# Scores over 64 rows without zero fills, and two start-up loads on another queue, in an attention and expert kernel

## The chip, the cores and the metric

The kernel runs on one core of one Trainium2 chip. The metric is the device time of one execution in microseconds, lower is better. The kernel before has a median of 407.23 us over three runs.

## The reference, cut to what matters

For each of 4 batches of 256 tokens with 256 channels, all in float32, a gated recurrence (forward and backward scan) makes `hid1` from the inputs. Attention with 16 heads of 16 channels follows, then a second gated form of the result, then 64 experts with a router, of which 6 count per token, and a shared expert.

```python
qkv = query @ Wqkv.T + bqkv
...
scores = jnp.einsum('bhqd,bhkd->bhqk', q, k) * HD ** 0.5
attn = jax.nn.softmax(scores, axis=-1)
out = jnp.einsum('bhqk,bhkd->bhqd', attn, v)
...
return out @ Wproj.T + bproj
```

## The kernel before, in words

**Layout.** Channels lie on partitions, in two chunks of 128 (`KC`); tokens run along the free dimension. All engines are programmed by hand, each with its own list of instructions and semaphore waits, in the order in which the code stands.

**Scores.** To get float32 accuracy out of single-pass matmuls, `q` and `k` are split into a high and a low part, `qk_hi` (ACT, L497) and `qk_lo` (DVE, L774). Each head then needs hi x hi, hi x lo, lo x hi and lo x lo, 16 channels each. `load_stack` (L315) builds this with DMAs: for half of the heads of a batch, 16 transfers in all per batch, it stacks four "roles" of 16 rows each onto partitions 0 to 63 (`STACK`) of `q_st` and `k_st`, so that one matmul adds the four products. The tiles have three slots (`SLOTS`), each for 8 heads; FFN weights use the third slot later as `t_hi` and `t_lo`.

**Two passes.** `scores` (L1142) computes the scores for the row maxima, two matmuls of 256 columns a head, over partitions 0 to 95 (`MAXROW`). DVE takes the maximum (L798), PE turns it (L1150), ACT and DVE negate and split it, and `load_rows` (L323) writes it as rows 96 and 97 of `q_st`, against two rows of ones in `k_st`. `shifted_scores` (L1161) computes scores minus maximum, over all 128 partitions, two matmuls a head, and ACT exponentiates (L513). `values` (L1174) multiplies with `v`, 16 matmuls of 32 columns for four heads. The partitions that hold neither stack nor maximum or ones (64 to 95 and 98 to 127) must be zero: at the start SP fills them, and the ones, by five DMAs from the small tiles `zeros` and `ones` (L280), after DVE has set those (L677, L678). PE waits for all five (`ld_ones`) before its first scores.

**The start.** SP issues, in this order, `vec` (L269) and `cond_sb` (L270), the inputs `f_sb` (L264) and `x_sb` (L267) of batch 0, the projection weights, batch 1's inputs, the `v` bias, the five fills, then both half stacks of batch 0, and only then the inputs of batches 2 and 3 with the later weights. ACT begins with a table load (L460) and waits for `vec` and `cond_sb`; DVE sums `cond_sb` (L703), and with ACT's results makes the decay factors (L713). Then DVE clips batch 0's inputs (L689 to L700, among them L693), ACT exponentiates (L476), POOL makes products (L395 to L400), DVE scans (L733), adds (L746) and bounds (L749) them.

**Order around the change.** PE interleaves the scores of a batch with the shifted scores and values of the one before and with projections (L1131, L1205), gate products (L1216) and transposes (L1184, L1194, L1225). DVE interleaves maxima with the scans of the next batches. After batch 3 comes the expert loop: 68 units, each with six matmuls of 512 columns up (L1260 to L1262) and six down (L1271 to L1273).

Of the kernel before, what the change touches and what calls it, by code (L numbers as in the profile page):

```python
# [17 lines left out]
P = 128  # L18
B, S, C = 4, 256, 256
# [3 lines left out]
HB = H // KC  # L23
# [9 lines left out]
TD = 64  # L33
ROLE = 4
STACK = ROLE * HD
MAXROW = 96
FULL = P
HT = 512
SCALE = float(HD) ** 0.5
SLOTS = 3  # L40
# [5 lines left out]
F32 = mybir.dt.float32  # L46
# [11 lines left out]
def bass_adaln_attn_ffn(nc, xT, fT, cond, vecs, w_in, w_out, gate_w, bv, gate_bias, tiles, out):  # L58
# [3 lines left out]
    with ExitStack() as ctx:  # L62
        def sb(name, shape, dt=F32):
            return ctx.enter_context(nc.sbuf_tensor(name, shape, dt))
# [9 lines left out]
        vec = sb("vec", [P, NVEC])  # L74
        cond_sb = sb("cond_sb", [P, B, TD])
# [31 lines left out]
        qk_lo = sb("qk_lo", [P, 2, KC, S], F32R)  # L107
        v_aug = sb("v_aug", [P, 2, QT, H, 32])
        ones = sb("ones", [2 * SHARED * B, S])
        zeros = sb("zeros", [MAXROW - STACK, S])  # L110
        q_st = sb("q_st", [P, SLOTS, HB, S], F32R)
        k_st = sb("k_st", [P, SLOTS, HB, S], F32R)
        mx = sb("mx", [P, 2, H, QT])
# [52 lines left out]
        ld_vec, ld_w, ld_gate = sem("ld_vec"), sem("ld_w"), sem("ld_gate")  # L166
        ones_ready, ld_ones = sem("ones_ready"), sem("ld_ones")
# [30 lines left out]
        def slot(b, half):  # L198
            return (KC * b + half) % SLOTS
# [8 lines left out]
        def bank_t(n):  # L208
            return ps[:, 2 + n % 2, :].rearrange("p (t q) -> p t q", t=QT)
# [6 lines left out]
        for b in range(B):  # L216
            nxt, last = b + 1 < B, b > 0
# [44 lines left out]
        def _(sp):  # L262
# [3 lines left out]
            def load_x(b):  # L266
                sp.dma_start(x_sb[:, :, tok(b)], xT[:, :, tok(b)]).then_inc(ld_x[b], 16)  # L267

            sp.dma_start(vec[:], vecs).then_inc(ld_vec, 16)  # L269
            sp.dma_start(cond_sb[:], cond.partition_broadcast(P)).then_inc(ld_vec, 16)  # L270
            load_f(0)
            load_x(0)
            sp.dma_start(wi[:], w_in).then_inc(ld_w, 16)
            load_f(1)
            load_x(1)
            sp.dma_start(bvb[:], bv.partition_broadcast(P)).then_inc(ld_w, 16)
            sp.wait_ge(ones_ready, 2)
            for st, r0, r1, src in ((q_st, STACK, MAXROW, zeros), (k_st, STACK, MAXROW, zeros), (k_st, MAXROW, MAXROW + 2, ones),
                                      (q_st, MAXROW + 2, FULL, zeros), (k_st, MAXROW + 2, FULL, zeros)):
                sp.dma_start(st[r0:r1].rearrange("p n h s -> p (n h) s").bitcast(F32),  # L280
                             src[0:r1 - r0].unsqueeze(1).broadcast_to([r1 - r0, SLOTS * HB, S])).then_inc(ld_ones, 16)

            def load_raw(t, k):

# [21 lines left out]
            def load_stack(b, half):  # L306

                n = slot(b, half)
                if turn(b, half) > 1:
                    sp.wait_ge(t_ready, HB * (KC * b + half - SLOTS + 1))  # L310
                for w in range(2):
                    for m, (part, ready) in enumerate(((qk_hi, qk_hi_ready), (qk_lo, qk_lo_ready))):
                        sp.wait_ge(ready, 4 * b + 2 * w + half + 1)
                        for role in ((m, m + 2), (2 * m, 2 * m + 1))[w]:
                            sp.dma_start((q_st, k_st)[w][role * HD:(role + 1) * HD, n].bitcast(F32),  # L315
                                         part[:, w, half].bitcast(F32)).then_inc(ld_stack[n], 16)

            def load_rows(b, half):

                for n, (src, ready) in enumerate(((nmax_hi, nmax_hi_ready), (nmax_lo, nmax_lo_ready))):  # L320
                    sp.wait_ge(ready, KC * b + half + 1)
                    dst = q_st[MAXROW + n:MAXROW + n + 1, slot(b, half)]
                    sp.dma_start(dst.rearrange("p h (t q) -> p (h t) q", t=QT).bitcast(F32),  # L323
                                 src[:, half, :].bitcast(F32)).then_inc(ld_rows[slot(b, half)], 16)

            load_stack(0, 0)
            load_stack(0, 1)
            load_f(2)
            load_x(2)
            sp.dma_start(wo[:], w_out).then_inc(ld_w, 16)  # L330
            load_f(3)
            load_x(3)
# [31 lines left out]
            with sp.Fori(0, (NT - HEAD - RING) // RING) as i:  # L364
                for k in range(RING):
                    n = RING * i + HEAD + RING + k
# [90 lines left out]
        @block.scalar  # L457
        def _(sc):
            a = nc.scalar
            a.preload_act_table_set("natural_log_exp_and_others")  # L460
            sc.wait_ge(ld_vec, 32)
            for n, v in enumerate((V_W1, V_W2)):
# [198 lines left out]
            with sc.Fori(0, (UNITS - 2 - HEAD) // RING) as i:  # L661
                for k in range(RING):
                    n = RING * i + HEAD + k
# [9 lines left out]
        def _(dve):  # L673
            v = nc.vector
            TT = v.tensor_tensor

            v.memset(ones[:], 1.0).then_inc(ones_ready, 1)  # L677
            v.memset(zeros[:], 0.0).then_inc(ones_ready, 1)  # L678
            v.memset(v_aug[:, :, :, :, HD:32], 1.0).then_inc(dve_const, 1)
            v.memset(gsum[:, :, G:G + 4], NONE).then_inc(dve_const, 1)  # L680
            v.memset(masked[:, :, E:E + 2], NONE).then_inc(dve_const, 1)
# [435 lines left out]
        def _(pe):  # L1117
            mm = nc.tensor.matmul
# [35 lines left out]
            def shifted_scores(b, h):  # L1154
                n = H * b + h
                if h % HB == 0:
                    pe.wait_ge(ld_rows[slot(b, h // HB)], 32 * turn(b, h // HB))
                if n >= 2:
                    pe.wait_ge(prob_ready, n - 1)
                for kt in range(QT):  # L1160
                    last = mm(bank_t(n)[:, kt], k_st[:, slot(b, h // HB), h % HB, kt * P:(kt + 1) * P],  # L1161
                              q_st[:, slot(b, h // HB), h % HB, :], start=True, stop=True)
                last.then_inc(t_ready, 1)

            def values(b, grp):
# [64 lines left out]
                project(0, name)  # L1230
            pe.wait_ge(ident_ready, 1)
            pe.wait_ge(dve_const, 1)
            pe.wait_ge(ld_ones, 80)
            def second_half(b):

                for h in range(HB):
# [102 lines left out]
            with pe.Fori(0, (NT - HEAD) // RING) as i:  # L1339
                for k in range(RING):  # L1340
                    n = RING * i + HEAD + k
# [10 lines left out]
            with pe.Fori(0, (NT - 2 - RING) // RING) as i:  # L1352
                for k in range(RING):
                    n = RING * i + NT + 2 + RING + k
# [49 lines left out]
```

## Time and profile before

| what | us |
|---|---|
| median of three runs | 407.23 |
| lowest and highest run | 405.05 and 407.5 |
| the profiled execution | 407.5 |
| its span, first to last instruction | 405.7 |
| mean granted TensorE clock in the span | 0.897 |

PE is TensorE's matmuls, PEld its weight loads, DVE VectorE, ACT ScalarE, POOL GpSimd, SP the engine that issues the DMAs here (SPq is its sequencer). A row of the timeline gives the start, the time it took, the engine, the line, the operation, what it writes and reads, and how often; in square brackets stands idle time of the engine before it and what ended that. Rows that follow each other on one engine and line are merged. The chain is the work that ended last, traced back from the last instruction.

### The profile page before, as it was taken

To read this page: it belongs to the slowest core of one execution; us is meant where nothing else is said; L and a number is where in the kernel's file an instruction comes from. 1 tells how busy PE (TensorE), PEld (TensorE's weight loads), DVE (VectorE), ACT (ScalarE), POOL (GpSimd) and SP (SyncE) were. 2 spreads that over 40 slices of the span, in tenths; PEclk is the share of its full clock that TensorE was granted. 3 is DMA by queue.
4 is the path that set the end of the run, shared out by engine and by line. 5 is a ranking of instruction groups with operands and counts; after the bars stand their busy time and mean duration, and the time that the engine had idled before them with its cause. 6 is when DMAs were issued, how large, how long until landed. Compare 5 with 4: busy or idle time off the path is not lost.

```text
span 405.7 us, 6025 instructions
## 1 busy us (share of the span) xinstructions
PE 318.1 (78%) x1552; PEld 243.8 (60%) x1552; DVE 323.4 (80%) x623; ACT 201.5 (50%) x373; POOL 129.6 (32%) x117
## 2 busy tenths in 40 slices
PE   0071369577964897877897897999999999999994
PEld 0050247345743584555575676888888788888882
DVE  6969997995689477886467997888888988888883
ACT  4112125334552246466455555656656666666651
POOL 3428443316161002001222333334334334334331
PEclk9995559958866798996899999999999999999999
DMA  6999607812480077310443555465656565656631
GB/s 192 183 182 156 149 2 89 111 13 46 60 106 2 2 104 94 93 35 7 144 142 120 160 165 186 145 197 190 195 181 193 175 199 193 196 184 187 195 140 52
DMA packets 37620, 52.37 MB, mean 129 GB/s; under 512 B 5248, under 2 KB 19424, under 8 KB 37600
## 3 DMA queue, kind: packets, MB, share of 16 engines
q1 hardware_dynamic: 37600, 52.13, 52.2%
q8 instruction: 9, 0.15, 0.2%
q14 instruction: 11, 0.09, 0.1%
HBM read 39.16 MB, written 1.33 MB: 100 GB/s over the span
## 4 chain that ended last, share of the span: by engine, by line
PE 55%; DVE 29%; issue 7%; ACT 5%; POOL 2%; DMA 1%; DVEq 0%; ACTq 0%; SPq 0%; POOLq 0%
PE ps L1260 7%; PE ps L1262 6%; PE ps L1271 6%; PE ps L1261 6%; PE ps L1272 6%; PE ps L1273 6%; DVE scan L733 6%; DVE mx L798 5%; PE ps L1131 5%; PE ps L1174 4%; PE ps L1142 2%; DVE q_st L951 2%; DVE scan L1055 2%; PE ps L1161 2%; DVE den L746 2%
## 5 line engine op out<-in xcount | busy, mean ns | idle before, releaser
L448 POOL TENSOR_TENSOR scan<-scan 128x512 f32<-128x512 f32 x68 | 73.2, 1076 | 137.7 <-ACT scan L576 135.9
L1060 DVE TENSOR_TENSOR qk_lo<-scan,qk_hi 128x512 fp32r<-128x512 f32 x68 | 69.3, 1018 | 30.7 <-ACT qk_hi L583 30.7
L576 ACT ACTIVATE scan<-ps 128x512 f32<-128x512 f32 x68 | 40.7, 598 | 49.1 <-PE ps L1262 48.9
L1142 PE MATMUL ps<-k_st,q_st 96*128 96x256 f32 x128 | 35.1, 390 | 32.5 <-DVE mx L798 20.5
L1271 PE MATMUL ps<-qk_hi,k_st 128*128 128x512 f32 x136 | 54.4, 400 | 4.5 <-DVE qk_lo L1060 4.3
L1260 PE MATMUL ps<-hid_hi,k_st 128*128 128x512 f32 x136 | 54.0, 397 | 2.0 <-DVE q_st L951 2.0
L569 ACT ACTIVATE k_st<-clip 128x512 fp32r<-128x512 f32 x68 | 42.8, 631 | 24.4 <-PE ps L1273 24.4
L1262 PE MATMUL ps<-hid_hi,q_st 128*128 128x512 f32 x136 | 53.8, 396 | 0.0
L513 ACT ACTIVATE prob<-ps 128x512 f32<-128x512 f32 x64 | 36.7, 593 | 34.4 <-PE ps L1161 33.9
L1261 PE MATMUL ps<-hid_lo,k_st 128*128 128x512 f32 x136 | 53.4, 393 | 0.0
L1272 PE MATMUL ps<-qk_lo,k_st 128*128 128x512 f32 x136 | 53.3, 392 | 0.0
L1273 PE MATMUL ps<-qk_hi,q_st 128*128 128x512 f32 x136 | 53.2, 391 | 0.0
L1142 PEld LDWEIGHTS ps<-k_st,q_st 96*128 96x128 f32 x128 | 24.7, 252 | 42.7 <-DVE mx L798 27.9
L951 DVE TENSOR_TENSOR q_st<-clip,k_st 128x512 fp32r<-128x512 f32 x68 | 48.6, 716 | 1.7 <-ACT k_st L569 1.7
L798 DVE TENSOR_REDUCE mx<-ps 128x2 f32<-128x512 f32 x64 | 42.6, 679 | 6.0 <-PE ps L1142 4.7
L1055 DVE TENSOR_TENSOR scan<-scan,ex 128x512 f32<-128x512 f32 x68 | 46.1, 679 | 0.2 <-DVE o_tok L818 0.2
L583 ACT ACTIVATE qk_hi<-scan 128x512 fp32r<-128x512 f32 x68 | 42.4, 624 | 2.8 <-DVE scan L1055 2.6
L1161 PE MATMUL ps<-q_st,k_st 128*128 128x256 f32 x128 | 32.5, 349 | 5.4 <-ACT prob L513 4.9
L1131 PE MATMUL ps<-hid,wi 128*128 128x256 f32 x64 | 20.9, 489 | 19.8 <-DVE hid L766 19.8
L1271 PEld LDWEIGHTS ps<-qk_hi,k_st 128*128 128x128 f32 x136 | 25.5, 188 | 14.5 <-DVE qk_lo L1060 8.2
L1260 PEld LDWEIGHTS ps<-hid_hi,k_st 128*128 128x128 f32 x136 | 25.5, 188 | 9.0 <-DVE q_st L951 3.5
L1161 PEld LDWEIGHTS ps<-q_st,k_st 128*128 128x128 f32 x128 | 23.8, 225 | 10.8 <-ACT prob L513 6.6
(117 smaller groups left out, 455.6 us busy)
## 6 DMA issues: line engine op xcount, KB each, us to landing
clip<-in_tiles SPq DMA_DIRECT2D x68, 256.0 KB, 3.0
ex<-gates SPq DMA_DIRECT2D x136, 128.0 KB, 2.9
q_st<-qk_hi SPq DMA_DIRECT2D x16, 128.0 KB, 3.9
q_st<-qk_lo SPq DMA_DIRECT2D x16, 128.0 KB, 4.6
k_st<-qk_hi SPq DMA_DIRECT2D x16, 128.0 KB, 5.3
k_st<-qk_lo SPq DMA_DIRECT2D x16, 128.0 KB, 6.0
f_sb<-in_fT SPq DMA_DIRECT2D x4, 256.0 KB, 8.6
x_sb<-in_xT SPq DMA_DIRECT2D x4, 256.0 KB, 9.3
```

What stands on the lines that cost most here:

```text
L448: g.tensor_tensor(sq[:, k], relu[:, k], relu[:, k], ALU.mult).then_inc(sq_ready, 1)
L798: v.tensor_reduce(mx[:, b % 2, h], bank_s(n), AX_X, ALU.max).then_inc(max_ready, 1)
L951: TT(t_lo[:, k], raw[:, k], t_hi[:, k].bitcast(F32), ALU.subtract).then_inc(t_lo_ready, 1)
L1060: TT(act_lo[:, k], act[:, k], act_hi[:, k].bitcast(F32), ALU.subtract).then_inc(act_lo_ready, 1)
L1142: last = mm(bank_s(n)[:, qt], q_st[0:MAXROW, slot(b, h // HB), h % HB, qt * P:(qt + 1) * P], k_st[0:MAXROW, slot(b, h // HB), h % HB, :], ...
L1161: last = mm(bank_t(n)[:, kt], k_st[:, slot(b, h // HB), h % HB, kt * P:(kt + 1) * P], q_st[:, slot(b, h // HB), h % HB, :], start=True, st ...
L1260: mm(bank_h(k), w_hi, x_hi, start=(c == 0), stop=False)
L1261: mm(bank_h(k), w_hi, x_lo, start=False, stop=False)
L1262: last = mm(bank_h(k), w_lo, x_hi, start=False, stop=(c == KC - 1))
L1271: mm(acc, w_hi, act_hi[:, k], start=first, stop=False, skip_group_check=True)
L1272: mm(acc, w_hi, act_lo[:, k], start=False, stop=False, skip_group_check=True)
L1273: last = mm(acc, w_lo, act_hi[:, k], start=False, stop=final, skip_group_check=True)
```

## The change

`MAXROW` becomes 64, so the maximum and the ones move to rows 64 and 65. The matmuls of `scores` run over 64 partitions and those of `shifted_scores` over 66. The tile `zeros`, its memset and the four fills with zeros are gone; the fill with ones stays. The loads of `vec` and `cond_sb` are issued by ACT ahead of its table load instead of by SP. SP issues batch 2's inputs between the two half stacks of batch 0 instead of behind both.

```diff
-MAXROW = 96
-FULL = P
+MAXROW = STACK
...
-        zeros = sb("zeros", [MAXROW - STACK, S])
...
-            sp.dma_start(vec[:], vecs).then_inc(ld_vec, 16)
-            sp.dma_start(cond_sb[:], cond.partition_broadcast(P)).then_inc(ld_vec, 16)
             load_f(0)
             load_x(0)
...
-            sp.wait_ge(ones_ready, 2)
-            for st, r0, r1, src in ((q_st, STACK, MAXROW, zeros), (k_st, STACK, MAXROW, zeros), (k_st, MAXROW, MAXROW + 2, ones),
-                                      (q_st, MAXROW + 2, FULL, zeros), (k_st, MAXROW + 2, FULL, zeros)):
-                sp.dma_start(st[r0:r1].rearrange("p n h s -> p (n h) s").bitcast(F32),
-                             src[0:r1 - r0].unsqueeze(1).broadcast_to([r1 - r0, SLOTS * HB, S])).then_inc(ld_ones, 16)
+            sp.wait_ge(ones_ready, 1)
+            sp.dma_start(k_st[MAXROW:MAXROW + 2].rearrange("p n h s -> p (n h) s").bitcast(F32),
+                         ones[0:2].unsqueeze(1).broadcast_to([2, SLOTS * HB, S])).then_inc(ld_ones, 16)
...
             load_stack(0, 0)
-            load_stack(0, 1)
             load_f(2)
             load_x(2)
+            load_stack(0, 1)
...
         def _(sc):
             a = nc.scalar
+            sc.dma_start(vec[:], vecs).then_inc(ld_vec, 16)
+            sc.dma_start(cond_sb[:], cond.partition_broadcast(P)).then_inc(ld_vec, 16)
             a.preload_act_table_set("natural_log_exp_and_others")
...
-            v.memset(zeros[:], 0.0).then_inc(ones_ready, 1)
...
-                    last = mm(bank_t(n)[:, kt], k_st[:, slot(b, h // HB), h % HB, kt * P:(kt + 1) * P],
-                              q_st[:, slot(b, h // HB), h % HB, :], start=True, stop=True)
+                    last = mm(bank_t(n)[:, kt], k_st[0:MAXROW + 2, slot(b, h // HB), h % HB, kt * P:(kt + 1) * P],
+                              q_st[0:MAXROW + 2, slot(b, h // HB), h % HB, :], start=True, stop=True)
...
-            pe.wait_ge(ld_ones, 80)
+            pe.wait_ge(ld_ones, 16)
```

## Rows read from the trace of the kernel before

**Rows 1.** The page: the chain that ended last, share of the span by engine.

```profile
PE 55%; DVE 29%; issue 7%; ACT 5%; POOL 2%; DMA 1%; DVEq 0%; ACTq 0%; SPq 0%; POOLq 0%
```

**Rows 2.** Windows: us, busy time of PE, PEld, DVE, ACT, POOL, clock, DMA share, GB/s.

```profile
5.00:30.00 25.00, 8.03 (x24) 6.33 (x24) 21.02 (x42) 5.76 (x11) 9.85 (x7) 1.00 1.06 202
...
45.00:57.00 12.00, 5.30 (x15) 3.53 (x15) 11.82 (x25) 1.83 (x5) 3.19 (x3) 0.50 0.13 43
```

**Rows 3.** Timeline of SP, first 40 us.

```profile
1.65 0.69 SPq L264 DMA_DIRECT2D f_sb<-in_fT  x1
...
12.43 3.76 SPq L280 DMA_DIRECT2D k_st<-zeros  x1
```

**Rows 4.** DMA issues by line: count, size of each.

```profile
q_st<-zeros SPq DMA_DIRECT2D x1, 768.0 KB
```

**Rows 5.** Timeline of PE, 37 to 42 us.

```profile
37.34 1.20 PE L1142 MATMUL ps<-k_st,q_st 96*128 96x256 f32 x4 [9.50 <-DMA k_st<-qk_lo]
```

**Rows 6.** The chain in order of time, 28 to 48 us: start, us, what.

```profile
32.28 1.33 POOL ekv L395
...
38.24 1.16 DVE scan L733 x2
...
42.85 0.60 DVE mx L798
```

**Rows 7.** Timeline of DVE, two operations that took long.

```profile
40.12 1.68 DVE L746 TENSOR_TENSOR den<-scan 128x512 f32<-128x512 f32 x1 [0.71 <-issue]
...
112.15 1.37 DVE L749 TENSOR_SCALAR den<-den 128x512 f32<-128x512 f32 x1
```

**Rows 8.** Timeline of all engines, first 6 us.

```profile
0.74 1.28 ACT L460 ACT_TABLE_LOAD   x1 [0.74 <-PEq L1397]
...
4.25 0.42 DVE L703 TENSOR_REDUCE tsum<-cond_sb 128x4 f32<-128x256 f32 x1 [1.75 <-DMA cond_sb<-in_cond]
...
5.63 0.60 DVE L713 TENSOR_SCALAR ps<-thalf,dbase 128x4 f32<-128x4 f32 x4
```

**Rows 9.** Timeline of SP and PE; the landing times of transfers to k_st up to 70 us.

```profile
33.39 1.40 SPq L315 DMA_DIRECT2D k_st<-qk_lo  x2
...
54.88 1.20 PE L1142 MATMUL ps<-k_st,q_st 96*128 96x256 f32 x4
...
DMA to landing us min/median/max: 5.3/7.3/10.0
```

**Rows 10.** PE's groups by form, 57 to 200 us: busy us, mean ns; idle before.

```profile
L1161 PE MATMUL ps<-q_st,k_st 128*128 128x256 f32 x128 | 32.5, 349 | 5.4 <-ACT prob L513 4.9
L1142 PE MATMUL ps<-k_st,q_st 96*128 96x256 f32 x108 | 28.0, 373 | 13.3 <-DVE mx L798 10.8 <-DMA k_st<-qk_lo 2.2
```

**Rows 11.** The chain in order of time, 87 to 178 us: start, us, what.

```profile
91.11 1.15 PE ps L1142 x4
...
100.00 3.11 PE ps L1131 x8
...
134.58 1.87 PE ps L1174 x16
...
143.24 0.48 PE ps L1142 x4
...
167.67 1.00 PE ps L1174 x16
168.68 0.80 PE ps L1142 x4
...
175.79 1.73 PE ps L1205 x8
```

**Rows 12.** Windows, columns as in rows 2.

```profile
110.50:114.00 3.50, 1.64 (x20) 0.85 (x20) 3.06 (x5) 2.34 (x6) 2.30 (x2) 0.98 0.21 52
82.50:86.00 3.50, 2.52 (x10) 1.86 (x8) 3.47 (x7) 1.19 (x2) 0.00 (x0) 0.50 0.00 0
163.00:166.50 3.50, 2.42 (x14) 1.61 (x12) 3.50 (x15) 2.62 (x5) 0.00 (x0) 1.00 0.11 12
```

## The prediction, made before the changed kernel was run

> **What bounds the kernel now.** I read the page first, for the chain of work that ended last: 55% of it is PE, 29% DVE, and DMA holds 1% [rows 1]. So traffic taken from the DMA queues pays only where an engine on the chain waits for it. From about 212 us on the kernel is the expert loop, which the change leaves alone. What it can touch lies before.
>
> Then the windows. From 5 to 30 us the DMA engines are loaded without a pause (share 1.06, 202 GB/s), from 45 to 57 us nearly idle (0.13) [rows 2]. SP's timeline says with what: the last zero fill of L280 is on the queue from 12.43 to 16.19 us [rows 3], and behind it comes the first stack transfer. The fills are twice 768 KB and twice 720 KB (30 rows in place of 32), 2976 KB, the largest item of that time [rows 4].
>
> Does anybody wait for them? PE sat idle for 9.5 us before its first scores because of the last stack transfer, which queues behind the fills [rows 5]. That looks like the prize, but the chain does not pass there. Between 32 and 43 us it goes through POOL's products of batch 1, DVE's scans, and DVE's first maximum at 42.85 [rows 6]. The first scores ran from 37.34 to 38.54 [rows 5], so they lay ready for over 4 us before DVE, which works in program order, came to them. If they come 5 us sooner they lie ready for 9 us.
>
> **The change part by part.**
>
> Zero fills and the `zeros` memset. Removed are four of five L280 transfers, some 15 us of traffic at 202 GB/s, and one short DVE memset in a time in which DVE then idles 1.75 us for `cond_sb` anyway [rows 8]. What hides the fills is the 4 us of DVE's own work ahead of its first maximum; were that gone, up to 5 us of PE's wait would be gained, now it is 0. The other end: four DVE instructions of the first 45 us are stretched by about 1.0 us each, as L746 at 40.12 (1.68 us, where the whole group's usual is about 0.7). If DMA traffic did that, its removal gives up to 4.0 us. But L749 takes 1.37 us at 112.15 too [rows 7], in a window with a DMA share of only 0.21 [rows 12]; what the stretched ones share is a POOL operation that has just begun, and POOL's work stays. I take 0 and keep -4.0 for the range.
>
> `vec` and `cond_sb` from SP to ACT. Everything on SP up to its first wait comes 0.91 us sooner (the first `f_sb` at 0.74 in place of 1.65) [rows 3]. None of it is on the chain: DVE starts `clips(0)` only after the decay products of L713 at 5.63 us, and these hang on `cond_sb`, which let L703 start at 4.25 [rows 8]. Behind the two issues on ACT stands the table load, 1.28 us, which moves from 0.74 to about 1.65 and ends at 2.93, still before 4.25 [rows 8]; ACT's first activation waits for the same transfer. But `cond_sb` now shares the engines with `f_sb`, issued in the same moment and not after it. At best it lands as now (0). At worst it waits for all 256 KB of `f_sb`, at 202 GB/s [rows 2] 1.3 us. I take +0.3, nearer to 0 because the two would be served side by side and `cond_sb` is half as large. No queue but SP's and ACT's is crossed.
>
> `f_sb` and `x_sb` of batch 2 ahead of the second half stack. Each issue holds SP for about 0.6 us, so the eight transfers of that half are 1.2 us late, unless the emptier queue gives it back. The last is issued at 34.8; the slowest `k_st` transfer took 10.0 us with the fills in its way: 34.8 + 1.2 + 10.0 = 46.0 us, and PE first needs that half at 54.88 [rows 9]. Cost 0, with 8 us of cover. Batch 2's input is wanted later still, so an earlier landing gains 0. What else is behind on SP (`wo`, batch 3, the gate weights) is pushed by nothing.
>
> Scores over 64 rows instead of 96, shifted scores over 66 instead of 128. Rows don't buy time: over the attention the 128-row line took 349 ns a matmul and the 96-row line 373 [rows 10]. So the direct gain is 0. Two side costs are possible, and no row shows either at 64 rows.
>
> First, the shape of the array. Where L1142 stands between two groups of 32-column matmuls (L1174), four of them hold 0.80 us of the chain; followed by L1161 they hold 0.48 [rows 11]. Two changes of shape thus cost 0.32 us, 0.16 each. If 64 rows are a shape of their own, each change between L1142 and a 128-row line costs anew. In TensorE's order there are 74 changes between L1142 and another line; those beside L1174 are paid already, and most others fall where PE waits for a maximum. On the chain I count 12 new ones: after L1142's pieces at 57.4, 87.9, 133.1, 166.9 and 174.8, before the one at 161.1, and on both sides of those at 62.2, 99.3 and 143.2. 12 x 0.16 = 1.9 us; the one end is 0, the other, all 74, would be 11.8. I take 1.0, since twelve of them have no cover but the price is known for columns only. The Trainium skill (TensorEngine Tiling, Tiling Modes) says that changing the tiling mode, and not just the tile, drains the engine. By it this term is the 1.9 us, without it 0.
>
> Second, the clock. TensorE has the lower level (0.50, which is 1.2 GHz) from 82.5 to 86 us, where its matmuls are these scores with idle time between them, and the full 2.4 GHz from 163 to 166.5 with much the same busy time (2.52 and 2.42 us of 3.5) [rows 12]. So the stretches with scores are not far from losing the full clock. If matmuls over half the array don't hold it up as the wider ones did, full stretches of batch 3 fall. The price, from rows at either level: from 166.9 to 170.5 the chain has L1174 x16 twice at about 1.0 (against 1.87 at the lower level) and two groups of four L1142 (0.80 against 1.15) [rows 11]: 1.7 + 0.7 = 2.4 us. At 175.8 it has L1205 x8 at 1.73, where L1131 x8, the same shape, took 3.11 at the lower clock [rows 11]: 1.4. Together 3.8; the other end is 0, as narrower matmuls can't be counted as more. I take the middle, 1.9. The Trainium skill (TensorE: Matmul & The Clock Gate, What's actually happening) says that the gate is set by how busy the PE has recently been. Taken by busy time, which the rows of the array don't change, the term is 0. No row here separates the two.
>
> **The sum.** The profiled execution took 407.5 us, 405.7 of it span and 1.8 around it, 0.3 above the median of the three runs, 407.2. From the median: 0 (fills) + 0.3 (start) + 0 (order of loads) + 1.0 (shape) + 1.9 (clock) = 410.4 us.
>
> **The rivals.**
>
> A: clock unmoved. 407.2 + 0.3 and 0 to 1.0 for the shape, so about 408. For it: durations don't follow rows [rows 10], and a gate by busy time sees no change. Against: rows 12 put these stretches near the edge.
>
> B: the clock loses more. Both stretches of batch 3 fall (3.8), one of batch 2 like the dearer of them falls too (2.4), and all 12 changes cost 0.16 (1.9): 407.2 + 0.3 + 8.1 = 415.6. It decides from the point where the run of L1142 and L1161 from 160 to 166 us no longer keeps the full clock. Against: L1131, L1205 and L1174 stand beside the scores and keep all 128 rows.
>
> C: faster. The DMA traffic did stretch the DVE operations (4.0), and with them goes the 0.7 us for which DVE idled before L746 [rows 7]: 407.2 - 4.7 = 402.5. For it: the fills fill just that stretch. Against: the stretched L749 outside it.
>
> **How the numbers follow.** Forecast (part of shape and clock): 0.47, its own range 408.5 to 413.5. A: 0.25. B: 0.20. C: 0.08. A measurement of this kernel tells about 1% from no change, so the limits are 403.1 and 411.3. Slower: 0.18 of the forecast's 0.47, and B: 0.38. Faster: C, 0.08. Within 1%: the rest, 0.54. The range 405.0 to 415.5 holds A, the forecast and the lower half of B; left out are C and B's upper half.
>
> **What would show it.** DVE's first maximum still at 42 to 44 us although PE's wait for `k_st` has shrunk by 5 us: the fills were hidden. If it comes at 40 or sooner, C is right. L703 at 4.5 in place of 4.25: the start term. From a last L1142 to the next L1161 more time than from one L1142 to the next: the shape term. A granted clock of 0.5 between 163 and 180 us, with L1174 x16 near 1.87 there: the clock term; full as before, A. The expert loop must keep its length; if it changes, something that I have not seen is at work and the prediction is wrong in kind.

## The result and the profile after

| | median us | runs | ratio to the kernel before |
|---|---|---|---|
| before, in the same session | 406.53 | 405.05 to 407.5 | |
| changed | 422.77 | 420.14 to 424.99 | 1.040 [1.033, 1.047] |

The change costs 4.0%, 16 us. A trace shows one execution, and executions of one kernel differ by up to 2% with the granted clock, so the time of the traced one stands in a table at the end of the experiments; for the changed kernel it is 424.84 us. The page of the changed kernel, its clock row and its chain by engine, and from the costliest groups the two kinds of scores (busy us, mean ns, idle before them):

```profile
PEclk9995559658955796558589999899999999999999
...
PE 58%; DVE 26%; issue 6%; ACT 5%; POOL 2%; DMA 1%; DVEq 0%; ACTq 0%; POOLq 0%
...
L1137 PE MATMUL ps<-k_st,q_st 64*128 64x256 f32 x128 | 38.2, 419 | 26.0 <-DVE mx L793 16.0
...
L1156 PE MATMUL ps<-q_st,k_st 66*128 66x256 f32 x128 | 38.9, 408 | 5.2 <-ACT prob L509 5.0
```

The same row of the kernel before:

```profile
PEclk9995559958866798996899999999999999999999
```

PE's share of the chain rose from 55% to 58% and DVE's fell from 29% to 26% [rows 1]. The lines moved up by five: L1142 is now L1137, L1161 is L1156. In the clock rows a digit is a 40th of the span, 10.6 us after and 10.1 before. Digits 16 to 18, where batch 3 lies, read 6, 5, 5 after and 8, 9, 9 before.

The start, timeline of all engines:

```profile
0.74 0.69 SPq L262 DMA_DIRECT2D f_sb<-in_fT  x1
...
1.16 0.45 ACTq L455 DMA_DIRECT2D cond_sb<-in_cond  x1
...
1.64 1.28 ACT L456 ACT_TABLE_LOAD   x1 [1.64 <-PEq L1392]
...
6.22 0.42 DVE L698 TENSOR_REDUCE tsum<-cond_sb 128x4 f32<-128x256 f32 x1 [3.98 <-DMA cond_sb<-in_cond]
```

SP starts 0.91 us sooner, as the prediction had it, but the sum over `cond_sb` starts at 6.22 in place of 4.25 [rows 8]. That is 1.97 us late, where I had put 0.3.

PE's first scores, and DVE's next to its first maximum:

```profile
37.42 1.19 PE L1137 MATMUL ps<-k_st,q_st 64*128 64x256 f32 x4 [7.79 <-DMA k_st<-qk_lo]
```

```profile
41.78 1.68 DVE L741 TENSOR_TENSOR den<-scan 128x512 f32<-128x512 f32 x1 [0.70 <-issue]
...
44.44 0.68 DVE L793 TENSOR_REDUCE mx<-ps 128x2 f32<-128x512 f32 x1
```

The fills are gone, and the addition after the scans still takes 1.68 us, to the hundredth what it took before, and idles 0.70 us ahead of it for 0.71 [rows 7]. The first maximum stands on the chain at 44.52, 1.7 us later than before [rows 6], no more than the start's 1.97. The scores lie ready for 5.8 us. So nothing of the fills' traffic was on the path, and the fills aren't what stretches DVE. (The DMA engines are as full from 40 to 42 us after as before, with shares of 1.16 and 1.15, so these lines don't say whether other traffic does.)

Now batch 3, the chain in order of time (start, us, what):

```profile
153.54 0.24 PE ps L1156 x2
...
166.55 0.43 PE ps L1156 x2
166.98 0.43 PE ps L1137 x2
...
170.03 0.72 PE ps L1156 x2
170.75 0.74 PE ps L1137 x2
...
174.60 1.87 PE ps L1169 x16
176.47 1.15 PE ps L1137 x4
```

From 165 to 171.5 us PE alone carries the chain, with shifted scores and scores by turns. In the kernel before, the chain of the same stretch passes mostly through DVE's maxima:

```profile
162.53 0.60 DVE mx L798
...
163.40 0.60 DVE mx L798
...
164.30 0.60 DVE mx L798
```

They come 0.87 to 0.90 us apart, and PE is done with a head in less. After, a pair (the two matmuls of one head in one of the two lines) takes 0.24 us at full clock where no change of shape precedes it (153.54), and 0.43 where one does (166.55 to 169.56): 0.19 for a change. At the lower clock such a pair takes 0.72. The windows of both kernels there (us, busy PE, PEld, DVE, ACT, POOL, clock, DMA share, GB/s), first after, then before:

```profile
164.00:168.00 4.00, 4.00 (x22) 2.35 (x14) 2.43 (x6) 2.08 (x5) 0.00 (x0) 0.70 0.90 97
...
172.00:176.00 4.00, 3.85 (x24) 2.11 (x23) 1.85 (x5) 1.39 (x3) 0.00 (x0) 0.50 0.06 16
176.00:180.00 4.00, 3.50 (x29) 1.54 (x21) 1.96 (x10) 0.77 (x2) 0.00 (x0) 0.50 0.79 250
```

```profile
164.00:168.00 4.00, 2.89 (x23) 2.23 (x27) 3.19 (x13) 2.31 (x5) 0.00 (x0) 1.00 0.01 1
...
172.00:176.00 4.00, 3.34 (x23) 2.70 (x22) 3.68 (x12) 2.09 (x4) 0.00 (x0) 1.00 0.28 97
176.00:180.00 4.00, 3.66 (x29) 2.65 (x31) 2.51 (x7) 2.89 (x8) 0.00 (x0) 1.00 0.00 0
```

In the first two windows PE is busier after than before, in the third nearly as busy (3.50 for 3.66 us), and yet it has 1.2 GHz in most of the first and all of the others, where before it had 2.4 GHz. That is the main place of the loss, and the experiments ask why. To compare them I read three times from each trace: DVE's first maximum of batch 3, that of the batch's second half, and PE's first expert matmul.

### The profile page after: what moved, and what is told of

The parts are those of the page before. It is cut to its first block, busy times and chain, and to the rows that moved or that the text cites. A ratio compares the mean times of both kernels' runs of the same rounds, so it can differ in the third digit from the quotient of the medians.

```text
span 423.0 us, 6020 instructions
## 1 busy us (share of the span) xinstructions
PE 342.7 (81%) x1552; PEld 255.9 (61%) x1552; DVE 323.0 (76%) x622; ACT 201.6 (48%) x373; POOL 129.4 (31%) x117
## 4 chain that ended last, share of the span: by engine, by line
PE 58%; DVE 26%; issue 6%; ACT 5%; POOL 2%; DMA 1%; DVEq 0%; ACTq 0%; POOLq 0%
PE ps L1255 6%; PE ps L1257 6%; DVE scan L728 6%; PE ps L1256 6%; PE ps L1266 6%; PE ps L1267 6%; PE ps L1268 6%; PE ps L1169 4%; DVE mx L793 4%; PE ps L1126 4%; PE ps L1137 4%; PE ps L1156 3%; DVE q_st L946 2%; DVE scan L1050 2%; PE ps L1200 2%
## 5 line engine op out<-in xcount | busy, mean ns | idle before, releaser
L1137 PE MATMUL ps<-k_st,q_st 64*128 64x256 f32 x128 | 38.2, 419 | 26.0 <-DVE mx L793 16.0
L1255 PE MATMUL ps<-hid_hi,k_st 128*128 128x512 f32 x136 | 55.1, 405 | 2.0 <-DVE q_st L946 2.0
L1257 PE MATMUL ps<-hid_hi,q_st 128*128 128x512 f32 x136 | 54.7, 402 | 0.0
L1256 PE MATMUL ps<-hid_lo,k_st 128*128 128x512 f32 x136 | 54.4, 400 | 0.0
L1137 PEld LDWEIGHTS ps<-k_st,q_st 64*128 64x128 f32 x128 | 26.2, 269 | 39.8 <-DVE mx L793 22.1
L1156 PE MATMUL ps<-q_st,k_st 66*128 66x256 f32 x128 | 38.9, 408 | 5.2 <-ACT prob L509 5.0
L1156 PEld LDWEIGHTS ps<-q_st,k_st 66*128 66x128 f32 x128 | 25.6, 248 | 15.4 <-ACT prob L509 6.8
```

Source lines behind the costliest of these rows:

```text
L1137: last = mm(bank_s(n)[:, qt], q_st[0:MAXROW, slot(b, h // HB), h % HB, qt * P:(qt + 1) * P], k_st[0:MAXROW, slot(b, h // HB), h % HB, :], ...
L1156: last = mm(bank_t(n)[:, kt], k_st[0:MAXROW + 2, slot(b, h // HB), h % HB, kt * P:(kt + 1) * P], q_st[0:MAXROW + 2, slot(b, h // HB), h % ...
L1255: mm(bank_h(k), w_hi, x_hi, start=(c == 0), stop=False)
L1256: mm(bank_h(k), w_hi, x_lo, start=False, stop=False)
L1257: last = mm(bank_h(k), w_lo, x_hi, start=False, stop=(c == KC - 1))
```

## The experiments

Kernels that were measured together share the runs of the kernel before. Its medians lay between 405.7 and 407.0 us, and each ratio is to the runs measured with it. A run is called by its first letter.

**The start. a_start_on_sp**: the changed kernel with `vec` and `cond_sb` on SP again.

```diff
+            sp.dma_start(vec[:], vecs).then_inc(ld_vec, 16)
+            sp.dma_start(cond_sb[:], cond.partition_broadcast(P)).then_inc(ld_vec, 16)
             load_f(0)
...
-            sc.dma_start(vec[:], vecs).then_inc(ld_vec, 16)
-            sc.dma_start(cond_sb[:], cond.partition_broadcast(P)).then_inc(ld_vec, 16)
```

> The changed kernel with one part undone: vec and cond_sb are issued by SP again, ahead of the inputs. In the changed kernel L698 (the sum over cond_sb) started at 6.21 us in place of 4.25. Theory 'sharing': cond_sb landed late because f_sb was issued in the same moment; back in front of it, the sum starts at 4.2 to 4.3 us and the time falls by 1.5 to 2.5 us from 422.8. Rival 'absorbed': the 2 us are taken up again by waits further on; the sum starts at 4.3 us but the time falls by less than 0.7 us.

Measured 419.13 us (418.68 to 423.74), ratio 1.031 [1.026, 1.035]. Three quarters of the loss remain, so the start is the smaller part. The gain, 3.6 us by the medians, is more than either expectation had, and the sum over `cond_sb` starts at 4.86 us, not at 4.2 to 4.3. DVE's first maximum starts at 43.07 in this trace, and at 42.77 in the kernel before: with the old order at the start and no fills with zeros, nothing is gained.

**b_start_on_act**: the kernel before with this edit alone, the other way round.

> The kernel before with one part of the change alone: vec and cond_sb are issued by ACT ahead of its table load. Theory 'sharing': the sum over cond_sb starts at 6.0 to 6.4 us (4.25 before) and the time is 1.5 to 2.5 us over the kernel before. Rival 'it takes the rest of the change': with the old row counts the delay is absorbed, and the time is within 0.7 us of before. If the sum starts at 4.5 or sooner, the delay needs the missing fills, and 'sharing' is wrong.

Measured 407.86 us (407.02 to 409.25), ratio 1.0029 [1.0008, 1.0050]: 1.2 us, between the two expectations. DVE's sum over `cond_sb` in its timeline:

```profile
6.49 0.42 DVE L703 TENSOR_REDUCE tsum<-cond_sb 128x4 f32<-128x256 f32 x1 [3.98 <-DMA cond_sb<-in_cond]
```

The transfer is as late with the fills in place as without. In the changed kernel the same edit makes 1.0306 into 1.040, some 4 us, though the intervals touch.

**h_inputs_wait**: b, and SP waits for both transfers before it issues `f_sb`.

```diff
+            sp.wait_ge(ld_vec, 32)
             load_f(0)
```

> The kernel before with vec and cond_sb issued by ACT, and SP's first f_sb held back until both have landed: nothing shares the engines with them. Theory 'sharing': cond_sb then lands about 3.0 us after its issue, so the sum over it starts at 4.2 to 4.9 us. Rival 'the other queue': a transfer issued by ACT takes longer by itself, and the sum still starts at 6 us or later. The inputs come later, so the whole kernel may be slower; only the start is read.

Measured 410.27 us in its one run. The timeline of DVE:

```profile
4.17 0.42 DVE L704 TENSOR_REDUCE tsum<-cond_sb 128x4 f32<-128x256 f32 x1 [1.67 <-DMA cond_sb<-in_cond]
```

With nothing beside it, the transfer from ACT lands at 4.17, as early as from SP [rows 8]. So ACT's queue isn't slow; what costs 2 us is that `f_sb` is under way at the same time.

**The fills and the order of loads. e_shift_98_rows**: the kernel before without the two upper fills, and the shifted scores over 98 rows.

```diff
-            for st, r0, r1, src in ((q_st, STACK, MAXROW, zeros), (k_st, STACK, MAXROW, zeros), (k_st, MAXROW, MAXROW + 2, ones),
-                                      (q_st, MAXROW + 2, FULL, zeros), (k_st, MAXROW + 2, FULL, zeros)):
+            for st, r0, r1, src in ((q_st, STACK, MAXROW, zeros), (k_st, STACK, MAXROW, zeros), (k_st, MAXROW, MAXROW + 2, ones)):
...
-                    last = mm(bank_t(n)[:, kt], k_st[:, slot(b, h // HB), h % HB, kt * P:(kt + 1) * P],
-                              q_st[:, slot(b, h // HB), h % HB, :], start=True, stop=True)
+                    last = mm(bank_t(n)[:, kt], k_st[0:MAXROW + 2, slot(b, h // HB), h % HB, kt * P:(kt + 1) * P],
+                              q_st[0:MAXROW + 2, slot(b, h // HB), h % HB, :], start=True, stop=True)
```

> The kernel before with the shifted scores over 98 rows in place of 128, and so without the two fills of rows 98 to 127; scores stay at 96 rows, start and order of loads as before. No half-height shape. Theory 'clock by rows': the lower row count weighs a little, so the granted clock falls a little below the 0.897 of before and the time lies 0.5 to 4 us above it, below the 5.9 us of 65 and 67 rows. Rival 'two levels only, half the array counts, three quarters don't': 407.0 plus or minus 0.7 and a clock of 0.89 to 0.90. 'Fills matter' would be a time at least 1 us below before.

Measured 407.02 us (404.61 to 408.24), ratio 1.0005 [0.998, 1.003], clock 0.897 as before. Half of the fill traffic and 30 rows of the shifted scores are worth nothing either way.

**k_order_only**: the kernel before with `load_stack(0, 1)` behind batch 2's inputs.

> The kernel before with only the order of the loads changed: f_sb and x_sb of batch 2 between the two half stacks of batch 0. By all theories 407 plus or minus 0.7, since the second half stack is wanted 8 us after it lands and batch 2's inputs later still. More than 1 us either way would be an effect that nothing here has named.

Measured 405.94 us (404.96 to 407.04), ratio 1.0002 [0.9985, 1.0019]: nothing.

**The rows. c_65_rows**: a, with one more row. The scores run over 65 rows and the shifted ones over 67; row 64 is set to zero by two small fills.

```diff
-MAXROW = STACK
+MAXROW = STACK + 1
...
+            for st in (q_st, k_st):
+                sp.dma_start(st[STACK:MAXROW].rearrange("p n h s -> p (n h) s").bitcast(F32),
+                             zeros[:].unsqueeze(1).broadcast_to([1, SLOTS * HB, S])).then_inc(ld_ones, 16)
```

> The changed kernel with vec and cond_sb on SP, and with the scores over 65 rows in place of 64 (row 64 of both tiles is filled with zeros by two small DMAs, maximum and ones stand in rows 65 and 66, the shifted scores run over 67 rows). The array works as little as at 64 rows, but 65 rows no longer fit a half-height shape. To be set beside the run with the start loads on SP. Theory 'shape': the price is the change of shape between L1137's and L1156's line; two matmuls of a line then take 0.24 us of the chain at the full clock where they took 0.43, and most of the 14 us go: the time comes to 405 to 411. Theory 'clock by rows': the fewer rows alone take the clock away; the pace at the full clock is 0.24 but the granted clock stays near 0.85 and at 0.5 over most of batch 3, and the time stays above 414.

Measured 412.9 us (412.56 to 413.69), ratio 1.016 [1.011, 1.020]. One row more takes 6.2 us off a, and what is left over the kernel before is 5.9. That lies between the two expectations: the price of the changes is gone, and a good part of the lower clock stays. Its chain in batch 3, where the clock is at the lower level:

```profile
162.64 0.43 PE ps L1161 x2
163.07 0.43 PE ps L1142 x2
163.49 0.43 PE ps L1161 x2
```

And a's, at the same level:

```profile
167.81 0.72 PE ps L1156 x2
168.53 0.72 PE ps L1137 x2
169.25 0.72 PE ps L1156 x2
```

So a change between 64 and 66 rows costs 0.72 - 0.43 = 0.29 us a group at the lower clock, and one between 65 and 67 nothing. The clock of c in batch 3:

```profile
169.00:173.00 4.00, 4.00 (x26) 2.51 (x26) 1.57 (x3) 1.25 (x3) 0.00 (x0) 0.50 0.17 61
...
177.00:181.00 4.00, 3.35 (x22) 2.64 (x21) 3.70 (x11) 2.50 (x5) 0.00 (x0) 1.00 0.02 4
```

It returns between these windows, at 175: later than in the kernel before (162) and sooner than in a's trace (185).

**d_before_scores64 and m_before_scores65**: the kernel before with all fills, the shifted scores over all 128 rows, and only the rows of the scores cut, to 64 and to 65.

```diff
-                    last = mm(bank_s(n)[:, qt], q_st[0:MAXROW, slot(b, h // HB), h % HB, qt * P:(qt + 1) * P],
-                              k_st[0:MAXROW, slot(b, h // HB), h % HB, :], start=True, stop=True)
+                    last = mm(bank_s(n)[:, qt], q_st[0:STACK, slot(b, h // HB), h % HB, qt * P:(qt + 1) * P],
+                              k_st[0:STACK, slot(b, h // HB), h % HB, :], start=True, stop=True)
```

(m has `STACK + 1` here.)

> The kernel before, fills and all, with one edit: the scores' matmuls read only rows 0 to 63 (rows 64 to 95 hold zeros, so nothing of the result is left out). The shifted scores keep all 128 rows. Theory 'shape': the changes of shape cost the same as in the changed kernel, 0.43 us for two matmuls at the full clock, and the time is 412 to 422. Theory 'clock by rows': only a part of the rows is gone (96 to 64 here, the 128 stay), so the time rises by no more than a third of the 14 us, to 408 to 411, and the pace at the full clock stays at 0.24.

> The kernel before with one edit: the scores' matmuls read rows 0 to 64 in place of 0 to 95 (rows 64 to 95 hold zeros, nothing of the result is left out); the shifted scores keep 128 rows. It differs by one row from the run with 64 rows in the kernel before (411 to 420 us). Theory 'shape': with 65 rows the array keeps its full-height shape, two matmuls take 0.24 us of the chain at the full clock, and the time falls back to 406 to 410. Rival 'rows': 65 rows are as good as 64, so this run costs the same as that one, above 411.

Measured: d 418.91 us, with three runs at 417.94 to 419.88 and one at 411.41; m 410.57 (405.81 to 410.77), ratio 1.007 [1.004, 1.011]. m's lowest two, 405.81 and 406.19, had a clock of 0.897, its six from 410.56 on one of 0.890. By the medians the last row is worth 8.3 us, but d's lowest run is only 0.6 us above m's highest, so the size is loose. The cause is the half-height shape with what hangs on it, since no fill and no transfer differs: in d's trace the first lower stretch of batch 3 lasts from 165 to 182 us, in m's from 158 to 165, almost as in the kernel before. So what m loses isn't what c loses: its trace is 3.1 us longer than that of the kernel before, 2.0 of it ahead of the first maximum of batch 3 and 1.6 in the expert loop. The chain of d at the lower clock has the same price as a's:

```profile
168.77 0.72 PE ps L1161 x2
```

**f_pairs_64 and g_pairs_before**: in the loop over a first half, scores and shifted scores are issued two heads at a time, which halves the changes there; f from a, g the same in the kernel before, as control.

```diff
-                    if b > 0:
+                    if b > 0 and h % 2 == 0:
                         shifted_scores(b - 1, HB + h)
-                    if h + 2 < HB:
+                        shifted_scores(b - 1, HB + h + 1)
+                    if h % 2 == 0 and h + 2 < HB:
                         scores(b, h + 2)
+                        scores(b, h + 3)
```

> The changed kernel with the start loads on SP (419.1 us), and in the loop over the first eight heads two heads of shifted scores, then two of scores, in place of one and one: the same matmuls with half of the changes of shape in that loop (7 fewer in each of batches 1 to 3 by the order). Theory 'shape': each change that is on the path is worth 0.19 us at the full clock and 0.29 at the lower one, as two matmuls take 0.43 and 0.72 us of the chain where 0.24 and 0.43 are usual; batch 3, where PE sets the pace, gives back about 2 us, and more if its clock recovers, so 413 to 418. Rival 'only the clock by rows matters': no gain from fewer changes, 418.5 to 420.

> Control of the run with pairs: the same new order of heads in the kernel before, where both lines have the full-height shape. Theory 'shape': no change of shape is saved, so the order alone gives 407.0 plus or minus 1. If the order alone gives 2 us or more, what the pairs give the changed kernel is not the shape.

Measured: f 423.15 us (421.52 to 424.3), ratio 1.041 [1.037, 1.045]; g 405.87 (404.52 to 406.44), ratio 1.000 [0.998, 1.002]. The expectation for f missed. Its chain in batch 3:

```profile
165.46 1.15 PE ps L1137 x4
166.61 1.15 PE ps L1156 x4
```

Four in 1.15 are 4 x 0.213 + 0.29: the change costs per group as in a, half as many of them stand there, and the batch's first half is 1.4 us shorter (13.6 for 15.0). But the clock stayed at the lower level from 159 to 190 us, in a's trace from 161 to 185, and took more than that back. So fewer changes alone don't bring the clock back.

**o_shift_64**: a, with the shifted scores over rows 0 to 63 too. It leaves out that the maximum is subtracted. Scores and shifted scores then have one shape.

```diff
-                    last = mm(bank_t(n)[:, kt], k_st[0:MAXROW + 2, slot(b, h // HB), h % HB, kt * P:(kt + 1) * P],
-                              q_st[0:MAXROW + 2, slot(b, h // HB), h % HB, :], start=True, stop=True)
+                    last = mm(bank_t(n)[:, kt], k_st[0:STACK, slot(b, h // HB), h % HB, kt * P:(kt + 1) * P],
+                              q_st[0:STACK, slot(b, h // HB), h % HB, :], start=True, stop=True)
```

> The changed kernel with the start on SP and the shifted scores over rows 0 to 63 as well: the two rows with the maximum and the ones are left out of the product, so the maximum isn't subtracted; all instructions and waits stay. Scores and shifted scores then have one shape. Theory (the changes of shape cost 0.19 and 0.29 us each and, through them, keep the lower clock): a head's two pairs of matmuls take 0.43 us at full clock and 0.85 us at the lower, and the time is that of 65 and 67 rows or less, 407 to 413 us, with the full clock back by 176 us. Rival (half-height matmuls don't hold the clock up, whatever stands beside them): no pitch of 0.72, but the clock stays at 0.50 over batch 3 until 185 us or longer, and the time is 414 to 418 us.

Measured 416.85 us (416.15 to 419.29), ratio 1.026 [1.021, 1.032]: the rival, not my theory. Its chain and its windows:

```profile
161.83 0.43 PE ps L1156 x2
162.27 0.25 PE ps L1137 x2
...
178.04 0.85 PE ps L1156 x4
```

```profile
169.00:173.00 4.00, 4.00 (x31) 2.05 (x34) 1.85 (x5) 0.98 (x2) 0.00 (x0) 0.50 0.46 147
...
177.00:181.00 4.00, 4.00 (x17) 3.44 (x18) 2.55 (x8) 1.68 (x3) 0.00 (x0) 0.50 0.01 4
```

The price of the changes is gone (0.25 for a pair, 0.85 for four at the lower clock), and the first half of batch 3 is as short as in the kernel before, 11.1 us. Yet the lower clock, which ends at 162, is back at 165 and stays until 186 us, as in a. In c the full clock was back at 175. o has a row or three fewer than c, and it still pays for changes of shape beside the lines over 128 rows; which of the two keeps its clock down, this pair doesn't say.

**The clock. i_filler_before**: the kernel before with idle matmuls in the head loops of batches 0 to 2, whose result nobody reads.

```diff
+            def filler(b, count):
+                if b > 0:
+                    pe.wait_ge(o_raw_ready, 4 * (b - 1) + 2)
+                for _ in range(count):
+                    mm(ps[:, 4 if b > 0 else 2, 0:256], wi[:, 0, 0:P], wi[:, 0, 0:256], start=True, stop=True)
...
                         scores(b, h + 2)
+                        if b + 1 < B:
+                            filler(b, (3, 2, 2)[b])
```

> The kernel before with idle matmuls: in the loop over the first eight heads of batches 0 to 2, where PE waits for DVE's maxima, PE multiplies a part of the weights (128 rows, 256 columns, into a PSUM bank that nobody reads then) three times after each head of batch 0 and twice in batches 1 and 2. Nothing reads it. Theory 'the clock is set by what PE does': the granted clock is full from about 48 us on in these loops, the projection L1131 x8 behind batch 0 takes 1.7 us in place of 3.4, L1174 x16 at 134 us takes 1.0 in place of 1.9; the time falls by 3 to 8 us to 399 to 404. Rival 'the added work sits on the path': the maxima come later by up to 0.7 us a head and the time rises above 409.

Measured 403.74 us (401.04 to 404.6), ratio 0.993 [0.991, 0.996], mean clock 0.943 in place of 0.897. The clock is a lever of this kernel, and this version beats both. A part of the expectation missed: the projection behind the first heads still ran at the lower level, with the idle work ahead of it:

```profile
58.65 3.15 PE ps L1131 x8
```

**l_filler_65**: the same in c.

> Scores over 65 rows, shifted scores over 67, start on SP, and the idle full-height matmuls in the head loops of batches 0 to 2 that took the kernel before from 406 to 403.7 us. Theory (what the fewer rows cost beside the shape is the granted clock alone): with PE kept busy the two kernels meet, 403.5 to 407 us, the clock at 0.92 or more in the span. Rival (the fewer rows cost something else, or the clock in batch 3, where no idle matmul stands, falls by itself): only the 2.8 us gained in the kernel before are gained here, 409 to 411 us, and batch 3 has the lower clock as before, 0.50 from 157 to 175 us.

Measured 410.45 us (406.03 to 412.32), ratio 1.008 [1.005, 1.012]. The rival holds: c gains 2.5 us by them, about what the kernel before gains, and they don't meet. Windows of l, then of i, at the same point of batch 3:

```profile
157.00:161.00 4.00, 4.00 (x28) 2.58 (x27) 2.10 (x4) 1.48 (x4) 0.18 (x1) 0.50 1.16 118
161.00:165.00 4.00, 4.00 (x19) 3.90 (x19) 3.93 (x16) 2.83 (x6) 0.00 (x0) 0.50 0.18 19
```

```profile
157.00:161.00 4.00, 3.69 (x22) 2.88 (x20) 3.47 (x13) 3.04 (x7) 0.00 (x0) 0.90 0.71 77
161.00:165.00 4.00, 3.10 (x30) 2.09 (x30) 3.07 (x9) 2.15 (x5) 0.00 (x0) 1.00 0.01 2
```

With 65 and 67 rows PE works without a pause at the lower level; with 96 and 128 it pauses and has the full one for all but the first part of a window.

**j_filler_64 and n_filler_64_low**: the same in a, in j with all 128 rows, in n with `wi[0:STACK, ...]` on both sides.

> The same idle matmuls in the changed kernel with the start loads on SP (419.1 us). Theory 'clock': batches 0 to 2 gain their full clock as in the kernel before, 3 to 8 us; batch 3, where PE sets the pace and no idle matmuls are put in, keeps the lower clock from 160 to 185 us, so the time comes to 411 to 416, still above the kernel before. Rival 'the clock is not the cause': full clock in batches 0 to 2 and yet no gain over 1 us.

> The changed kernel with the start on SP and the same idle matmuls, now over rows 0 to 63, so that they add no change of shape (with full-height ones it took 432.98 us). Theory (those full-height idle matmuls cost by their changes of shape): 14 to 17 us of that are gone, and the time is 416 to 420 us; if half-height matmuls do hold the clock up, it returns in batches 1 and 2 and the time is 412 to 416. Rival (the idle matmuls cost by their own length at the lower clock, 0.29 us each on the path): 426 us or more, with the clock at 0.50 in most of 80 to 110 us.

Measured: j 432.98 us (430.51 to 439.21), ratio 1.062 [1.058, 1.066]; n 439.02 (438.67 to 439.28), ratio 1.080 [1.076, 1.084]. Both expectations missed. The traces are of runs at 439.21 us, j's longest, its others being at 430.5 to 433.9, and at 439.28. A head of batch 1 on j's chain, then on n's:

```profile
82.54 2.00 PE ps L1233 x4
84.55 0.43 PE ps L1156 x2
84.97 0.72 PE ps L1137 x2
```

```profile
86.25 1.71 PE ps L1233 x4
87.96 0.72 PE ps L1156 x2
88.68 0.72 PE ps L1137 x2
```

Both heads take 3.15 us. The changes are equally many: in j the idle matmuls share the shape of the shifted scores, in n that of the scores, and either way two groups of a head carry 0.29. So what I had blamed after j, more changes, was wrong; what costs is the idle matmuls themselves, two in 1.71 us at the lower clock, 0.85 each where I had reckoned with 0.29. In batch 1 that level held from 77 to 108 us in j and from 81 to 112 in n, with PE busy almost without a pause. In i, with the same order of work and the scores over 96 and 128 rows, the clock was at full from 62 to 96.

Batch 0, where no shifted scores stand in the loop, sets j and n apart. The same window of j, then of n:

```profile
48.00:52.00 4.00, 4.00 (x19) 2.75 (x17) 3.96 (x8) 0.00 (x0) 0.88 (x1) 1.00 0.01 1
```

```profile
48.00:52.00 4.00, 4.00 (x13) 3.19 (x11) 3.32 (x6) 0.00 (x0) 1.25 (x1) 0.50 0.01 3
```

The scores have 64 rows in both, and PE is busy for all of the 4 us in both. With the idle matmuls over 128 rows the clock is at full, with the same ones over 64 at the lower level, and it stays there until 67 us. j has more changes of shape in this loop, n none, so it isn't the changes that keep the clock down here; it is the rows.

**The traces side by side.** Milestones of batch 3, in us:

| kernel | rows of scores, shifted | traced run | first maximum | to second half | to first expert matmul | lower level in this time |
|---|---|---|---|---|---|---|
| before | 96, 128 | 407.5 | 157.0 | 10.7 | 39.3 | 158 to 162, 182 to 189, 192 to 196 |
| i, with idle matmuls | 96, 128 | 403.48 | 153.0 | 10.6 | 39.2 | 154 to 158, 178 to 185, 188 to 192 |
| m | 65, 128 | 410.62 | 159.0 | 11.5 | 38.8 | 158 to 165, 185 to 193 |
| d | 64, 128 | 419.87 | 163.1 | 13.5 | 44.0 | 165 to 182, 195 to 203 |
| c | 65, 67 | 412.99 | 158.0 | 11.9 | 43.8 | 157 to 175, 188 to 202 |
| l, with idle matmuls | 65, 67 | 410.08 | 155.1 | 11.9 | 43.7 | 154 to 172, 185 to 199 |
| a | 64, 66 | 423.74 | 162.1 | 15.0 | 48.4 | 161 to 185, 194 to 212 |
| o | 64, 64 | 417.1 | 157.6 | 11.1 | 48.4 | 158 to 162, 165 to 186, 192 to 206 |
| changed | 64, 66 | 424.84 | 160.8 | 12.7 | 49.5 | 159 to 166, 170 to 190, 197 to 214 |

The way from the first maximum to the experts is 39, 44 or 48 us and more. It grows as the rows get fewer and the lower level lasts longer, and idle matmuls in the batches before don't change it (i, l). In k, which leaves the rows alone, it is 37.6, so steps under 2 us mean nothing. That a and o both have 48.4 doesn't show that the changes between the two kinds of scores are free: a's trace is of its longest run, 4.6 us over its median, with a clock of 0.844 where its other runs have 0.859 to 0.863. Every kernel has a further lower stretch ahead of the experts, some 10 us in the kernel before, 14 in c and o, 17 in a and the changed kernel, so part of the loss lies there, behind the scores of batch 3.

## Why the prediction was wrong, point by point

**The fills and the order of loads, 0 and 0**: right, and for the reason given. e, k, a's first maximum (43.07 for 42.77) and the changed kernel's show it. Rival C, that the fills stretch DVE, is refuted by the 1.68 us of L741, which takes as long without them.

**The start, +0.3**: the mechanism, `cond_sb` beside `f_sb`, was right (h), its size wrong. The trace shows 1.97 us where I had a worst case of 1.3, taken as 256 KB at the mean rate. In the kernel before it is worth 1.2 us (b), so even the worst case was not far off there; in the changed one some 4, with touching intervals. Why it is dearer there isn't shown; a and the changed kernel have the lower level over different stretches of batch 3.

**The shape, +1.0**: 64 rows are a shape of their own, and a change costs 0.19 us at full clock and 0.29 at the lower one, near the 0.16 that I had taken from the columns. The part that failed is the count. I counted 12 changes on the chain of the kernel before and called the others covered by PE's wait for maxima. In batch 3 a head's matmuls then took less than DVE's maximum; with two changes a head they take 0.86 us at full clock, just DVE's pace, and 1.44 at the lower, where PE becomes the bound: the first half takes 12.7 us in the changed kernel's trace and 15.0 in a's, in place of 10.7. The Trainium skill (TensorEngine Tiling, Tiling Modes) says that changing the tiling mode drains the engine; the chain agrees in that a change costs 0.19 or 0.29 us. With my count of 12 that gives 2.3 to 3.5 us.

**The clock, +1.9**: this is the step that failed most. I saw that full stretches of batch 3 might fall, priced two of them at 3.8 together and took the middle between that and 0. Shape and clock were 2.9 us in my sum; a against the kernel before measured 12.1. Measured from c against the kernel before, without any price of a shape, it is 5.9 us with 65 rows, and from o, where only the changes between the two kinds of scores are gone, 10 us (ratio 1.026) with 64, less what o still pays beside the 128-row lines. The direction was right, but I priced only parts of the chain between 166.9 and 177.5 us, whereas in the changed kernel the lower level lasted to 190 and came again from 197 to 214, and in the kernel before it was gone from 162 to 182. The Trainium skill (TensorE: Matmul & The Clock Gate, What's actually happening) says that the gate goes by how busy the PE has recently been. Here the measurement differs: with PE busy for 4.00 of 4.00 us from 48 to 52, j had the full clock with its idle matmuls over 128 rows and n the lower one with the same over 64. The kernel before has such a window too (88 to 92 us, 4.00 of 4.00 at 0.50), so a busy window alone shows nothing; it is the pair that does.

**Together**: by the ratios the 16.2 us are some 3.8 for the start (changed against a), 1.7 for the changes of shape between scores (a against o, intervals overlapping), 4.3 for 64 in place of 65 and 67 rows (o against c, with o's changes beside the lines over 128 rows in it) and 6.4 for 65 in place of 96 and 128 (c against before). Rival B named this mechanism and its turning point, "the run of L1142 and L1161 from 160 to 166 us no longer keeps the full clock", and the trace shows much of that; but its 415.6 was built from the same short list of stretches. The limit of the range, 415.5, was thus no bound of the two unknown costs.

**What would show it**: L703 near 4.5 (it came at 6.2), the longer pitch, and a clock of 0.5 between 163 and 180 with L1174 at 1.87 were the right places to look; the last two came true. The expert loop didn't quite keep its length: from the first expert matmul to the end of the span it is 212.7 us for 209.4. The first of them runs at the lower level, which lasts to 214 us. But g and k, which leave all rows as they were, have 211.0 too, so that half of it is no effect of the change.

**Still open**: by which rule the clock follows the rows. 98 shifted rows for 128 change nothing (e), 65 rows of scores alone don't delay the clock in batch 3 (m), 65 and 67 together do (c), 64 do more (o), and full-height idle matmuls hold it up beside half-height scores in batch 0 but not in batch 1, where half-height shifted scores are added (j). Neither a wider series of heights nor one of shares was run. Nor do the runs say what the changes of shape beside the lines over 128 rows are worth by themselves.

## What to carry to other kernels

Rows that hold only zeros can be worth keeping. Before they are cut, read what clock the stretch holds, and whether the cut crosses a height at which the array's shape changes. Count the changes in the engine's whole order and not on its present chain, because an engine that was not the bound can become it through a new price per group. Traffic that no engine on the chain waited for was worth nothing here, though it was 2976 KB. Two transfers that start together share the engines, so a small one on which all else hangs is issued first; holding the others back until it had landed was dearer (h, 410.27 us in its one run) than letting them share (b, 407.86).

## What the runs showed of the hardware that I had not expected

- Between matmuls over 64 rows and over 66 or 128, each group pays 0.19 us at 2.4 GHz (0.43 for 0.24) and 0.29 at 1.2 GHz (0.72 for 0.43). Between 65 and 67 rows nothing is paid.
- The granted clock follows the rows too: batch 3 had its full clock back at 162 us with 96 and 128 rows, at 175 with 65 and 67, at 185 to 190 with 64. With PE busy for 4.00 of 4.00 us, idle matmuls over 128 rows beside scores over 64 had the full clock, the same over 64 the lower one (j and n, 48 to 52 us). 98 in place of 128 rows changed nothing.
- A `cond_sb` issued at 1.16 us beside `f_sb` let DVE start at 6.2 to 6.5 us, alone at 4.17; issued by SP just ahead of `f_sb`, at 4.25 with the fills behind and at 4.73 to 4.86 without them (c, a).
